# Four samples through eight layers: the loop over pairs of samples written out as two streams of two samples

## The chip, the cores and the metric

One NeuronCore of one Trainium2 chip runs the whole kernel. The metric is the device time of one launch in microseconds (us), the median of several runs. Engines are named as in the profile: PE (TensorE matmuls), PEld (its weight loads), DVE (VectorE), ACT (ScalarE), POOL (GpSimd), SP (SyncE, which issues most DMAs). Each engine takes its instructions strictly in program order, and engines meet only at semaphores.

## What is computed

The reference takes a tensor of 4 x 512 x 128 numbers (four samples of 512 tokens, 128 features) through eight layers, each with a layer norm ahead of it and a residual add behind it. In order, with the names used below:

- **ssd**: a state space layer with 16 heads. Projection to 1024 channels, causal convolution over 4 taps, SiLU, a linear recurrence over 512 tokens with 64 states, a gate, a norm and a projection back.
- **ffn**: a feed-forward layer that mixes each token with the token before it.
- **mamba**: a selective scan over 256 channels and 16 states, with its own norm inside.
- **gelu**: a mixture of 8 experts (top 2, computed densely, weighted afterwards) with GELU.
- **attn**: linear attention with 16 heads of width 8.
- **tern**: a feed-forward layer of five products with ternary weights.
- **scan**: a second scan, with 16 states.
- **silu**: a second mixture of 8 experts with gate, up and down products and SiLU.

Samples do not depend on each other; the layers of one sample depend on each other strictly.

## The kernel before

**Storage.** A sample is held as X, 128 tokens on partitions by 4 chunks by 128 features. All weights lie in SBUF except the experts', which are streamed through `expert_ring` with RING = 3 slots, 512 KB an expert for gelu and 768 KB for silu. There are two sets of working tiles (`BIG1`, `BIG2`, `MT`, `KEY`, `UP`, `CV` and so on) and two halves of PSUM, four banks each: one set for stream 0 and one for stream 1. One tile is shared by both streams: `PARTS`, the split query, key and value of attn. The attn of stream 1 may fill it only when the last product of stream 0 that reads it is done (`act.wait_ge(a_r[0], a_r.at(0, -1))`, line 780).

**Streams and turns.** Each engine has one Python generator per layer (`state_space`, `feed_forward`, `mamba`, `experts_gelu`, `attention`, `ternary`, `last_scan`, `experts_silu`), which yields at points where the engine may go over to the other stream. `whole` chains the eight layers of one sample; `walk` builds two such chains and takes steps from them in an order written out by hand in `RUNS`: one list of run lengths for each engine, alternately for stream 0 and stream 1. So the order in which an engine's two streams interleave is fixed when the program is built, and an engine that waits for a step of one stream does not take the other's.

**Pairs.** The program of each engine is a hardware loop of two passes (`Fori(0, 4 // NS)`). A pass takes two samples, one in each stream, through all eight layers. At its end the engines meet (`end_of_pair`): each drains and counts up `arrived`; SP stores the two samples, waits for the stores and for all four engines, clears every semaphore of the body and lets the engines go again (lines 483 to 505). In the next pass SP first loads the two X and then the first three experts.

```python
with sp.Fori(0, 4 // NS) as i:
    for s in STREAMS:
        sp.dma_start(X[s][:], x_d[i * NS + s]).then_inc(x_in[s], 16)
    ...
    sp.wait_ge(stored, 16 * NS)
    sp.wait_ge(arrived, 4)
    ...
```

**Lines that matter below.** In mamba the four DVE operations of one of 16 rounds are line 1131 (input times B), line 1139 (two scans, one per 128 channels) and line 1149 (state times C); POOL does lines 559 and 547 beside them, ACT lines 730 and 737, PE lines 1550 and 1533. The experts' up products are lines 1612 (gelu) and 1632 (silu), their down products run through the helper of line 1369, and line 1216 adds the weighted result to X. The rounds of attn are lines 1265, 1268 and 1275 on DVE and 1661 on PE. The large products of tern are line 1691, those ahead of them line 1680. Line 1336 ends scan. Line 973 is a residual add.

Of the kernel before, what the change touches and what calls it, by code (L numbers as in the profile page):

```python
# [22 lines left out]
U32 = mybir.dt.uint32  # L23
# [8 lines left out]
NS = 2  # L32
PAD = 3
# [41 lines left out]
for _k, _w in CCOLS:  # L75
# [14 lines left out]
RING = 3  # L90
# [13 lines left out]
    "act": [  # L104
# [6 lines left out]
    "dve": [  # L111
# [35 lines left out]
def expert_loads():  # L147

    met = [0] * NS
    order = []  # L150
    for s in turns("loads"):
        order.append((met[s] // NE, s, met[s] % NE))
        met[s] += 1
    return order


def network(nc, x_d, w_d, p_d, c_d, sel_d, a_d, e1_d, e3_d, r8_d, out_d, layers=NLAYERS):
# [8 lines left out]
    with ctx:  # L166
# [9 lines left out]
        X = [sb(f"x{s}", [P, NC, P]) for s in range(NS)]  # L176
        XT = [sb(f"xT{s}", [P, PAD + T]) for s in range(NS)]
        BIG1 = [sb(f"big1_{s}", [P, 8, T]) for s in range(NS)]
        BIG2 = [sb(f"big2_{s}", [P, 4, T]) for s in range(NS)]
        MT = [sb(f"mt{s}", [P, NMT]) for s in range(NS)]  # L180
        KEY = [sb(f"key{s}", [P, NKEY]) for s in range(NS)]
        XN = [KEY[s][:, 0:T].rearrange("p (c n) -> p c n", c=NC) for s in range(NS)]
        PARTS = sb("qkv_parts", [P, 2, 3, T], F32R)
        QSPL = [sb(f"q128_{s}", [96, T]) for s in range(NS)]
        Q128 = [q[0:N0, :] for q in QSPL]
        BT = [sb(f"bT{s}", [N0, T]) for s in range(NS)]
        UP = [sb(f"up{s}", [P, 2, PAD + T]) for s in range(NS)]
# [15 lines left out]
        stat = [sb(f"stat{s}", [P, NC, 2, 6]) for s in range(NS)]  # L203
        mv = [sb(f"mv{s}", [P, NC, 2]) for s in range(NS)]
        ve = [sb(f"ve{s}", [P, NC]) for s in range(NS)]
        rstd = [sb(f"rstd{s}", [P, NC]) for s in range(NS)]
# [3 lines left out]
        negr = [sb(f"negr{s}", [N3, 8]) for s in range(NS)]  # L210
        lg = [sb(f"lg{s}", [P, 4, NC, NE]) for s in range(NS)]
        top = [sb(f"top{s}", [P, NC, 8]) for s in range(NS)]
        topi = [sb(f"topi{s}", [P, NC, 8], U32) for s in range(NS)]
        topf = [sb(f"topf{s}", [P, NC, 8]) for s in range(NS)]
        cmb = [sb(f"cmb{s}", [P, NC, NE]) for s in range(NS)]
        cmbT = [BT[s][0:NE, :] for s in range(NS)]
        sm4 = [sb(f"sm4_{s}", [P, 4, NC]) for s in range(NS)]
# [9 lines left out]
        arrived = sem("arrived")  # L227
# [5 lines left out]
        body_sems = []  # L233

        def body_sem(name):
            body_sems.append(sem(name))
            return body_sems[-1]

        x_in = [body_sem(f"x_in{s}") for s in range(NS)]
        ring_in = [body_sem(f"ring_in{i}") for i in range(RING)]  # L240
        dve_own = body_sem("dve_own")
        act_own = body_sem("act_own")

        g_dma, g_row, g_ps, g_sum = (body_sem(f"g_{n}") for n in ("dma", "row", "ps", "sum"))


        stage_sems = {(e, n, s): body_sem(f"{e}_stage{n}_stream{s}")
                      for e, m in (("pe", 9), ("act", 7), ("dve", 9), ("pool", 4)) for n in range(m) for s in range(NS)}
# [198 lines left out]
        def end_of_pair(eng, name):  # L447
            eng.drain().then_inc(arrived, 1)
            eng.wait_ge(go[name], 1)
            eng.sem_clear(go[name])  # L450
# [1401 lines left out]
```

## Time and profile before

| | |
|---|---|
| runs of the kernel | 1715.9, 1718.95 and 1725.7 us, median 1718.95 |
| span of the profiled execution | 1720.2 us |
| instructions | 16059 |
| PE busy | 1389.9 us, 81% of the span |
| DVE busy | 1005.5 us, 58% |
| ACT busy | 661.1 us, 38% |
| POOL busy | 240.7 us, 14% |
| DMA | 54.62 MB, 32 GB/s over the span |

The span runs from the first to the last instruction; it is 1.2 us above the median of the runs, so spans and times can be read against each other directly. The two passes are copies of each other: every marker of the second stands 850.0 us behind the same marker of the first (the first line 1131 at 204.7 and 1054.7 us). Stages can therefore be read from the first pass alone. In the tables of the trace PEclk is the granted clock of TensorE as a share of full speed; a matmul record's end is modelled, so a sum of busy time counts overlaps once.

### The profile page before, as it was taken

How to read it: one execution, taken by the hardware profiler on the slowest of the kernel's cores; microseconds unless marked ns; L12 is line 12 of the kernel's file. 1: busy time of each engine (PE TensorE's matmuls, PEld its weight loads, DVE VectorE, ACT ScalarE, POOL GpSimd, SP SyncE). 2: the span in 40 equal slices, each digit the busy share in tenths (PEclk: the TensorE clock that was granted, in tenths of full speed). 3: DMA queues.
4: the chain of work that ended last, by engine and by line, in shares of the span. 5: the costliest groups of instructions: out<-in, count | busy, mean ns of one | idle time of the engine just before them, and what ended most of it. 6: DMA issues, size and time to landing. Idle time of an engine off the chain costs nothing. (4 is left out here: it accounts for less than half of the span.)

```text
span 1720.2 us, 16059 instructions
## 1 busy us (share of the span) xinstructions
PE 1389.9 (81%) x5628; PEld 817.5 (48%) x5628; DVE 1005.5 (58%) x2001; ACT 661.1 (38%) x1024; POOL 240.7 (14%) x192
## 2 busy tenths in 40 slices
PE   1977654479999998999948875545799999989997
PEld 1435321136665554666624452112466655546665
DVE  4576799975464535353327668999554554353543
ACT  2433564335434354232224325633353333542321
POOL 1100135621000000000020002365210000000000
PEclk9989766669999998999979896656799999989999
DMA  6000000001111000112110000000011110002121
GB/s 268 1 0 1 1 0 0 1 0 62 62 37 55 0 1 0 53 58 77 59 58 1 1 1 1 0 0 0 15 59 61 43 37 0 1 0 73 59 76 44
DMA packets 13455, 54.62 MB, mean 32 GB/s; under 512 B 1320, under 2 KB 3496, under 8 KB 12976
## 3 DMA queue, kind: packets, MB, share of 16 engines
q1 hardware_dynamic: 12784, 48.55, 8.1%
q10 hardware_dynamic: 576, 4.87, 0.7%
q8 instruction: 52, 0.85, 0.2%
q14 instruction: 43, 0.35, 0.1%
HBM read 52.37 MB, written 1.05 MB: 31 GB/s over the span
## 5 line engine op out<-in xcount | busy, mean ns | idle before, releaser
L1369 PEld LDWEIGHTS ps<-expert_ring,big 128*128 128x128 f32 x2048 | 238.4, 192 | 28.7 <-issue 25.4
L1369 PE MATMUL ps<-expert_ring,big 128*128 128x128 f32 x2048 | 239.1, 275 | 2.4 <-DVE x L1216 2.4
L1632 PE MATMUL ps<-xT,expert_ring 128*128 128x512 f32 x512 | 236.6, 612 | 2.3 <-ACT cv L771 1.3
L513 POOL TENSOR_TENSOR rstd<-ve,nhalf 128x4 f32<-128x4 f32 x44 | 45.2, 1027 | 1071.9 <-DVE ve L933 930.0
L1139 DVE TENSOR_TENSOR_SCAN up<-cv,big 128x512 f32<-128x512 f32 x128 | 181.8, 1464 | 7.6 <-ACT cv L737 7.0
L1216 DVE SCALAR_TENSOR_TENSOR x<-ps,cmb,x 128x128 f32<-128x128 f32 x256 | 72.0, 344 | 192.5 <-PE ps L1369 189.2
L1550 PE MATMUL ps<-q,row_pick 96*128 96x512 bf16 x128 | 67.0, 551 | 145.5 <-DVE big L1149 110.2
L771 ACT ACTIVATE cv<-ps,params 128x512 f32<-128x512 f32 x128 | 87.5, 686 | 242.2 <-PE ps L1632 242.2
L1239 DVE SCALAR_TENSOR_TENSOR big<-ps,params,cv 128x512 f32<-128x512 f32 x128 | 95.5, 750 | 127.5 <-PE ps L1632 112.0
L1632 PEld LDWEIGHTS ps<-xT,expert_ring 128*128 128x128 f32 x512 | 96.2, 195 | 115.5 <-issue 105.0
L758 ACT ACTIVATE big<-ps,params 128x512 f32<-128x512 f32 x128 | 86.1, 686 | 125.2 <-PE ps L1612 124.7
L559 POOL TENSOR_TENSOR big<-big,mt 128x512 f32<-128x512 f32 x64 | 95.4, 1491 | 255.4 <-DVE up L1139 144.1
L1612 PE MATMUL ps<-xT,expert_ring 128*128 128x512 f32 x256 | 126.1, 623 | 0.0
L1550 PEld LDWEIGHTS ps<-q,row_pick 96*128 96x128 bf16 x128 | 15.3, 120 | 221.7 <-DVE big L1149 154.5
L1691 PE MATMUL ps<-big,weights 128*128 128x512 f32 x256 | 117.3, 593 | 0.7 <-DVE x L1216 0.7
L1533 PE MATMUL ps<-big,consts 128*128 128x512 f32 x128 | 104.5, 917 | 5.0 <-DVE big L1149 5.0
L1369 PE MATMUL ps<-weights,big 128*128 128x128 f32 x608 | 86.5, 304 | 13.9 <-DVE big L1290 5.1
L737 ACT ACTIVATE cv<-big,nega 128x512 f32<-128x512 f32 x128 | 87.3, 716 | 21.8 <-DVE up L1139 21.4
L1369 PEld LDWEIGHTS ps<-weights,big 128*128 128x128 f32 x608 | 82.4, 217 | 26.2 <-DVE big L1290 6.8
L730 ACT ACTIVATE mt<-ps 128x512 f32<-128x512 f32 x64 | 37.2, 594 | 138.0 <-PE ps L1550 137.8
L547 POOL TENSOR_TENSOR mt<-mt,big 128x512 f32<-128x512 f32 x60 | 85.7, 1431 | 17.9 <-DVE big L1149 16.9
L1421 PE MATMUL ps<-big,mt 128*128 128x512 f32 x160 | 74.1, 620 | 4.1 <-ACT big L639 4.1
(230 smaller groups left out, 1952.7 us busy)
## 6 DMA issues: line engine op xcount, KB each, us to landing
expert_ring<-in_e_dram SPq DMA_DIRECT2D x32, 768.0 KB, 4.3
expert_ring<-in_e_dram SPq DMA_DIRECT2D x32, 512.0 KB, 3.3
weights<-in_w_dram ACTq DMA_DIRECT2D x1, 3072.0 KB, 12.7
weights<-in_w_dram SPq DMA_DIRECT2D x1, 1600.0 KB, 12.7
big<-in_sel_dram SPq DMA_DIRECT2D x1, 1024.0 KB, 7.0
x<-in_x_dram SPq DMA_DIRECT2D x4, 256.0 KB, 7.7
out_dram<-x SPq DMA_DIRECT2D x4, 256.0 KB, 3.7
big<-in_c_dram SPq DMA_DIRECT2D x1, 1008.0 KB, 9.3
```

Source lines behind the costliest of these rows:

```text
L547: pool.tensor_tensor(total, total, BIG2[s][:, 3, :], ALU.add).then_inc(m_acc[s], 1)
L559: pool.tensor_tensor(BIG2[s][:, 1, :], BIG1[s][:, 3, :], MT[s][:, 0:T], ALU.mult).then_inc(m_d1[s], 1)
L737: act.activation(CV[s][:, j, :], BIG1[s][:, j, :], ACT.Exp, scale=nega[:, j * NM + n:j * NM + n + 1]).then_inc(m_da[s], 1)
L758: act.activation(BIG1[s][:, 4 * (e % 2) + k, :], bank(s, k % 3), ACT.Gelu, bias=pr("mb1", 4 * e + k)).then_inc(g.act[s], 1)
L771: act.activation(CV[s][:, k % 2, :], bank(s, (8 * e + 2 * k) % 3), ACT.Silu, bias=pr("bg", 4 * e + k)).then_inc(g.act[s], 1)
L1139: dve.tensor_tensor_scan(UP[s][:, j, PAD:PAD + T], CV[s][:, j, :], BIG2[s][:, j, :], 0.0, ALU.mult, ALU.add).then_inc(m_scan[s], 1)
L1239: dve.scalar_tensor_tensor(BIG1[s][:, 4 * (e % 2) + k, :], bank(s, (8 * e + 2 * k + 1) % 3), pr("bu", 4 * e + k), CV[s][:, k % 2, :], ALU. ...
L1369: last = pe.matmul(bank4(s, k)[:, c, :], lhs(b, c), rhs(b), start=(b == 0), stop=(b == blocks - 1))
L1533: pe.matmul(bank(s, 0), ident, BIG2[s][:, 2, :], start=(n == 0), stop=(n == NM - 1))\
L1612: pe.matmul(bank(s, k % 3), ring[:, slot, k * P:(k + 1) * P], XT[s][:, PAD:PAD + T], start=True, stop=True).then_inc(g.up[s], 1)
L1632: pe.matmul(bank(s, b % 3), ring[:, slot, r * T + k * P:r * T + (k + 1) * P], XT[s][:, PAD:PAD + T], start=True, stop=True).then_inc(g.up[ ...
L1691: last = pe.matmul(bank(s, j), w(name, (4 * b + j) * P, P), BIG1[s][:, src + b, :], start=(b == 0), stop=(b == 3))
```

## The change

The hardware loop is gone. There are four samples (`NB = 4`), each with an X tile of its own; stream 0 takes samples 0 and then 2, stream 1 takes samples 1 and then 3, one behind the other in one chain of sixteen layers (`whole` now loops over `range(s, NB, NS)`). Working tiles and PSUM halves stay per stream. `end_of_pair` with its drain, its clearing of semaphores and its meeting is removed; semaphores count on through both samples of a stream (`Signal.at` adds a whole round's count for the second one). SP loads all four X at the start, streams the experts of all four samples through a ring of RING = 4 slots, and stores the four results at the end. The general form of ssd, which this input does not take, is unrolled over two rounds behind its one branch. `RUNS` has new lists, twice as long; each turn in them goes to the stream that has come less far.

```diff
-RING = 3
+RING = 4
...
 RUNS = {
     "pe": [
-        1, 1, 1, 1, 1, 1, 8, 1, 3, 2, 1, 1, 1, 1, 2, 2, 1, 1, 1, 1, 1, 2, 1, 1, 2, 1, 1, 1, 1, 1, 1,
...
+        1, 1, 1, 1, 1, 1, 2, 2, 1, 1, 1, 1, 1, 1, 1, 1, 1, 1, 1, 1, 2, 2, 1, 1, 1, 1, 2, 2, 2, 2, 2, 2, 2,
...
+        10, 1, 13, 1, 21, 2, 1, 7, 1, 2, 1, 5, 2, 5, 1, 7, 1, 2, 1, 1, 1, 2, 1, 1, 1, 6, 1, 1, 87, 2, 2, 135],
...
     "loads": [
-        8, 8, 8, 8],
+        2, 2, 1, 1, 1, 1, 1, 1, 1, 1, 1, 1, 1, 1, 8, 8, 8, 8, 8, 8],
...
-        X = [sb(f"x{s}", [P, NC, P]) for s in range(NS)]
+        X = [sb(f"x{i}", [P, NC, P]) for i in range(NB)]
-        BIG1 = [sb(f"big1_{s}", [P, 8, T]) for s in range(NS)]
+        BIG1 = [sb(f"big1_{s}", [P, 8, T]) for s in range(NS)] * ROUNDS
...
         def whole(programs, s):
-            for program in programs:
-                yield from program(s)
+            for i in range(s, NB, NS):
+                for program in programs:
+                    yield from program(i)
...
-            with sp.Fori(0, 4 // NS) as i:
-                for s in STREAMS:
-                    sp.dma_start(X[s][:], x_d[i * NS + s]).then_inc(x_in[s], 16)
+            for i in range(NB):
+                sp.dma_start(X[i][:], x_d[i]).then_inc(x_in[i], 16)
...
-                sp.wait_ge(stored, 16 * NS)
-                sp.wait_ge(arrived, 4)
-                sp.sem_clear(arrived)
-                sp.sem_clear(stored)
-                for x in body_sems:
-                    sp.sem_clear(x)
-                sp.drain()
-                for e in ("pe", "act", "dve", "pool"):
-                    sp.sem_inc(go[e], 1)
+            for i in range(NB):
+                sp.wait_ge(x_done[layers - 1][i], x_done[layers - 1].at(i, -1))
+                sp.dma_start(out_d[i], X[i][:]).then_inc(stored, 16)
+            sp.wait_ge(stored, 16 * NB)
...
                     if s and k == 0:
-                        act.wait_ge(a_r[0], a_r.at(0, -1))
+                        act.wait_ge(a_r[s - 1], a_r.at(s - 1, -1))
...
-            with pe.Fori(0, 4 // NS):
-                with pe.If(alike == 0):
-                    first_block_general(pe, "pe", state_space(True))
-                walk("pe", [state_space(False), feed_forward, mamba, experts_gelu, attention, ternary, last_scan,
-                      experts_silu])
-                end_of_pair(pe, "pe")
+            with pe.If(alike == 0):
+                first_block_general(pe, "pe", state_space(True))
+            walk("pe", [state_space(False), feed_forward, mamba, experts_gelu, attention, ternary, last_scan,
+                         experts_silu])
```

The order in which PE takes its turns, read off the lists against the number of turns that each layer has on PE (ssd 73, ffn 5, mamba 70, gelu 60, attn 35, tern 45, scan 8, silu 92). "a | b" means that turns of both stand interleaved; the number is the sample.

| before, each pass (samples 0 and 1) | after |
|---|---|
| ssd 0 ahead, ssd 1 behind it | ssd 0 and ssd 1 in step, then ffn 0, ffn 1 |
| ffn 0 and the start of mamba 0, between the end of ssd 1 and ffn 1 | mamba 0 and mamba 1, round by round in step |
| mamba 0, mamba 1 some rounds behind | gelu 0 and gelu 1, expert by expert in step |
| gelu 0, with the last rounds of mamba 1 | attn 0 all but alone (32 turns in a row; attn 1 waits for `PARTS`) |
| gelu 1, with all of attn 0 and the first half of tern 0 | tern 0 (34 turns in a row) with the first 3 of 8 rounds of attn 1 |
| attn 1, with the second half of tern 0 | scan 0, with the other 5 rounds of attn 1 and the start of tern 1 |
| tern 1, with scan 0 | silu 0, with tern 1 and scan 1 |
| silu 0, with scan 1 | silu 1, with ssd 2 |
| silu 1 (80 turns in a row) | mamba 2, with ssd 3 and ffn 3 |
| the meeting, then the same again | gelu 2, with mamba 3 |
| | gelu 3, with attn 2 |
| | tern 2, with the start of attn 3; scan 2, with the rounds of attn 3 |
| | silu 2 alone (87 turns in a row, behind the first 8 turns of tern 3) |
| | the rest of tern 3, scan 3 and silu 3, alone (135 turns in a row) |

The lists of DVE, ACT and POOL show the same pairing.

## Rows read from the trace of the kernel before

**Rows 1.** The page: busy time of the engines over the span.
```profile
PE 1389.9 (81%) x5628; PEld 817.5 (48%) x5628; DVE 1005.5 (58%) x2001; ACT 661.1 (38%) x1024; POOL 240.7 (14%) x192
```

**Rows 2.** Busy time by stage: stretch, its length, then each engine's busy time, PEclk, DMA.
```profile
0.00:37.00 37.00, 2.47 (x9) 1.54 (x10) 17.35 (x55) 6.05 (x12) 2.25 (x6) 1.00 0.79 312
37.00:206.00 169.00, 137.16 (x531) 78.98 (x531) 109.63 (x214) 71.17 (x113) 15.46 (x17) 0.89 0.00 1
167.60:204.70 37.10, 27.86 (x127) 17.34 (x125) 23.84 (x66) 21.47 (x30) 3.25 (x3) 0.83 0.00 0
206.00:374.00 168.00, 87.33 (x175) 32.80 (x174) 164.55 (x210) 72.96 (x113) 84.41 (x60) 0.63 0.00 0
374.00:862.40 488.40, 469.62 (x2105) 296.24 (x2104) 216.30 (x534) 182.61 (x282) 18.36 (x17) 0.97 0.12 41
862.40:885.70 23.30, 0.00 (x0) 0.00 (x0) 4.88 (x26) 1.28 (x1) 1.97 (x2) 0.62 0.33 107
1711.00:1720.20 9.20, 0.57 (x6) 0.38 (x4) 1.13 (x4) 0.00 (x0) 0.00 (x0) 0.68 0.10 29
```

**Rows 3.** Timeline at the meeting: start, length, engine, line.
```profile
862.44 1.13 DVE L1216 SCALAR_TENSOR_TENSOR x<-ps,cmb,x 128x128 f32<-128x128 f32 x4 [3.93 <-PE ps L1369]
...
881.78 0.87 DVE L938 BATCH_NORM_STATS2 stat<-x 128x6 f32<-128x128 f32 x4 [18.21 <-issue]
```

**Rows 4.** Busy time in two double rounds of mamba, columns as in rows 2.
```profile
310.30:318.60 8.30, 5.30 (x10) 1.50 (x8) 8.27 (x9) 3.59 (x6) 4.73 (x4) 0.71 0.00 0
318.60:328.80 10.20, 4.48 (x8) 1.69 (x8) 10.20 (x9) 3.97 (x6) 7.02 (x5) 0.67 0.00 1
```

**Rows 5.** Line 1139, the scan: shortest, median and longest duration in ns.
```profile
L1139 DVE TENSOR_TENSOR_SCAN up<-cv,big x128: 1190/1216/2228, 207.4 to 1264.9; 128x512 f32<-128x512 f32 x128
```

**Rows 6.** The chain: an expert's down product, up products of silu, of gelu.
```profile
1549.03 3.57 PE ps L1369 x32
1552.60 6.87 PE ps L1632 x16
...
1276.28 3.44 PE ps L1612 x8
```

**Rows 7.** Timeline of DVE: gelu 1 ends; first round of attn 1; its end.
```profile
539.04 1.13 DVE L1216 SCALAR_TENSOR_TENSOR x<-ps,cmb,x 128x128 f32<-128x128 f32 x4 [5.65 <-PE ps L1369]
...
552.73 0.69 DVE L1265 TENSOR_TENSOR cv<-ps,cv 128x512 f32<-128x512 f32 x1 [2.02 <-ACT cv L787]
...
581.14 0.69 DVE L973 TENSOR_TENSOR x<-x,ps 128x512 f32<-128x512 f32 x1 [1.92 <-PE ps L1369]
```

**Rows 8.** Timeline of DVE: two rounds of mamba 1 beside gelu 0.
```profile
404.27 0.68 DVE L1131 TENSOR_TENSOR big<-ps,big 128x512 f32<-128x512 f32 x1
...
411.37 0.69 DVE L1131 TENSOR_TENSOR big<-ps,big 128x512 f32<-128x512 f32 x1
```

**Rows 9.** Groups: the large products of tern, four samples together.
```profile
L1691 PE MATMUL ps<-big,weights 128*128 128x512 f32 x256 | 117.3, 593 | 0.7 <-DVE x L1216 0.7
```

**Rows 10.** Timeline of scan 0 in the second pass: its start, a run of tern, its end.
```profile
1453.28 0.69 DVE L973 TENSOR_TENSOR x<-x,cv 128x512 f32<-128x512 f32 x1
...
1472.38 14.76 PE L1691 MATMUL ps<-big,weights 128*128 128x512 f32 x34
...
1504.59 1.13 DVE L1336 SCALAR_TENSOR_TENSOR x<-ps,rstd,x 128x128 f32<-128x128 f32 x4 [2.62 <-PE ps L1369]
```

**Rows 11.** Timeline of the second pass: scan 1 ends; routing of silu 1 ends.
```profile
1591.91 0.86 DVE L1336 SCALAR_TENSOR_TENSOR x<-ps,rstd,x 128x128 f32<-128x128 f32 x3
...
1614.85 1.15 PE L1369 MATMUL ps<-rows,bT 8*128 8x128 f32 x8
```

**Rows 12.** Timeline of ACT: a table load between two activations.
```profile
1440.22 0.69 ACT L796 ACTIVATE cv<-ps,params 128x512 f32<-128x512 f32 x1 [0.36 <-PE ps L1680]
1440.92 1.28 ACT L804 ACT_TABLE_LOAD   x1
1442.22 1.26 ACT L804 ACTIVATE big<-ps,params 128x512 f32<-128x512 f32 x2
```

More of the change, by code:

```diff
@@ L32 @@
 NS = 2
+NB = 4
+ROUNDS = NB // NS
 PAD = 3
@@ L151, in expert_loads @@
     for s in turns("loads"):
-        order.append((met[s] // NE, s, met[s] % NE))
+        n = met[s] // NE
+        order.append((n % 2, s + NS * (n // 2), met[s] % NE))
         met[s] += 1
@@ L202, in network @@
         sc = sb("setup_cols", [P, 17])
[L203 to L206, printed above, removed]
+        stat = [sb(f"stat{s}", [P, NC, 2, 6]) for s in range(NS)] * ROUNDS
+        mv = [sb(f"mv{s}", [P, NC, 2]) for s in range(NS)] * ROUNDS
+        ve = [sb(f"ve{s}", [P, NC]) for s in range(NS)] * ROUNDS
+        rstd = [sb(f"rstd{s}", [P, NC]) for s in range(NS)] * ROUNDS
         flag = sb("all_alike", [1, 1], I32)
@@ L209, in network @@
         ones64 = sb("ones64", [N0, P])
[L210 to L217, printed above, removed]
+        negr = [sb(f"negr{s}", [N3, 8]) for s in range(NS)] * ROUNDS
+        lg = [sb(f"lg{s}", [P, 4, NC, NE]) for s in range(NS)] * ROUNDS
+        top = [sb(f"top{s}", [P, NC, 8]) for s in range(NS)] * ROUNDS
+        topi = [sb(f"topi{s}", [P, NC, 8], U32) for s in range(NS)] * ROUNDS
+        topf = [sb(f"topf{s}", [P, NC, 8]) for s in range(NS)] * ROUNDS
+        cmb = [sb(f"cmb{s}", [P, NC, NE]) for s in range(NS)] * ROUNDS
+        cmbT = [BT[s][0:NE, :] for s in range(NB)]
+        sm4 = [sb(f"sm4_{s}", [P, 4, NC]) for s in range(NS)] * ROUNDS
         in_sem = {n: sem(f"in_{n}") for n in ("p", "c", "selr", "sel", "r8", "a")}
@@ L230, in network @@
         stored = sem("stored")
[L233 to L247, printed above, removed]
+        x_in = [sem(f"x_in{i}") for i in range(NB)]
+        ring_in = [sem(f"ring_in{i}") for i in range(RING)]
+        dve_own = sem("dve_own")
+        act_own = sem("act_own")
+        g_dma, g_row, g_ps, g_sum = (sem(f"g_{n}") for n in ("dma", "row", "ps", "sum"))
+        stage_sems = {(e, n, s): sem(f"{e}_stage{n}_stream{s}")
                       for e, m in (("pe", 9), ("act", 7), ("dve", 9), ("pool", 4)) for n in range(m) for s in range(NS)}
@@ L257, in S @@
             nth[engine] = n + 1
-            bases = [raised.get((engine, n), 0)] * NS
-            raised[engine, n] = bases[0] + total
-            return Signal([stage_sems[engine, n, s] for s in range(NS)], bases, total)
+            base = raised.get((engine, n), 0)
+            raised[engine, n] = base + total
+            return Signal([stage_sems[engine, n, s] for s in range(NS)], base, total,
+                          lambda r: (r - general_round[0]) * raised[engine, n])
         class Norm:
@@ L445, in network, with first_block_general @@
         block = ctx.enter_context(nc.Block())
[L447 to L450, printed above, removed]
-        def first_block_general(eng, name, program):
-            for s in STREAMS:
-                for _ in program(s):
-                    pass
-            if name != "pool":
-                eng.drain().then_inc(general_ended, 1)
-                eng.wait_ge(go[name], 1)
-                eng.sem_clear(go[name])
-                return
-            eng.wait_ge(general_ended, 3)
-            eng.sem_clear(general_ended)
-            for x in (*stage_sems.values(), dve_own, act_own, g_dma, g_row, g_ps, g_sum):
-                eng.sem_clear(x)
-            eng.drain()
-            for e in ("pe", "act", "dve"):
-                eng.sem_inc(go[e], 1)
+        def first_block_general(eng, name, program, own=None):
+            for r in range(ROUNDS):
+                general_round[0] = r
+                if own:
+                    own[0] = 0
+                for s in STREAMS:
+                    for _ in program(r * NS + s):
+                        pass
+                if name != "pool":
+                    eng.drain().then_inc(general_ended, 1)
+                    eng.wait_ge(go[name], 1)
+                    eng.sem_clear(go[name])
+                    continue
+                eng.wait_ge(general_ended, 3)
+                eng.sem_clear(general_ended)
+                for x in (*stage_sems.values(), dve_own, act_own, g_dma, g_row, g_ps, g_sum):
+                    eng.sem_clear(x)
+                eng.drain()
+                for e in ("pe", "act", "dve"):
+                    eng.sem_inc(go[e], 1)
+            general_round[0] = 0
+            if own:
+                own[0] = 0
         @block.sync
@@ L1341, in _ @@
             alike = dve.value_load(flag[0:1, 0:1], min_val=0, max_val=1)
[L1343 to L1350 removed]
+            with dve.If(alike == 0):
+                first_block_general(dve, "dve", state_space(True), own)
+            walk("dve", [state_space(False), feed_forward, mamba, experts_gelu, attention, ternary, last_scan,
+                         experts_silu])
         @block.tensor
```

102 lines of the change are left out of this document (41 added, 61 removed), and 63 rows, old and new, of the table RUNS.

## The prediction

> **What bounds the kernel now.** I read the engines' busy times first. PE is busy for 81% of the span and no other engine for more than 58% [rows 1], but that is a mean over unlike stages, so I then cut the first pass into stages [rows 2]. From 374 to 862 us PE is busy 469.6 of 488.4 us (96%, clock 0.97): both experts' layers, attn, tern and scan are bound by PE, because something of the other sample always stands beside a chain that waits. From 206 to 374 us it is DVE that is full, 164.6 of 168 us, with PE at half and at clock 0.63: the rounds of mamba. From 37 to 206 us neither is full (PE 137, DVE 110 of 169): the two ssd. Between the passes lie 23.3 us without a matmul. The timeline says why: DVE ends the last sum at 863.6 and starts the next sample at 881.8 [rows 3], 18.2 us for stores, clearing and loads, and the rest is the first norm and transposes.
>
> So 850 us of a pass are about 169 of mixed work, 168 under DVE, 488 under PE and 23 of nothing. The question is what each of these becomes when the turns change.
>
> **The change, part by part.** The lists fix which work can lie beside which, so I add up stages, each at the engine or chain that limits it. All sums are against the span of the profiled execution, 1720.2 us, which is 1.2 above the median.
>
> *Removed.* The meeting: 23.3 us [rows 2, 3], on the path once. *Moved, at next to nothing:* SP now issues four X loads and four expert loads instead of two and three ahead of the first norm's work; DMA is busy 0.79 in the first 37 us [rows 2], so this costs 0 to 3 us, and I take 0, since samples 0 and 1 still come first. Stores of samples 0 and 1 now stand behind all expert loads on SP's queue; nobody waits for them before the end. RING 4 hides a load further ahead; PE at 96% shows that three slots sufficed. The wait for `PARTS` is the old one, with samples 2 and 3 added.
>
> *Stages of the new order*, as the end of each in us from the start:
>
> (a) Start 37 [rows 2]. ssd 0, 1 and ffn 0, 1 in step: before, 169 us to the end of ffn 1, with some 10 us of PE and of DVE work of mamba 0 in it (estimate, from the busy times of 167.6 to 204.7). Bounds 127 (the rest of PE's 137 back to back) and 169; I take 145, nearer the middle, as both samples now end together. End 182.
>
> (b) mamba 0 and 1 in step. Front: 37 us before from the end of ffn 0 to the first round [rows 2]; with the second sample's share of DVE, 45. Rounds: a double round took 8.3 and 10.2 us [rows 4]; 16 at the mean, 9.25, are 148 (bounds 133 and 163). Tail 8 (estimate). Together 201, end 383. PE idles here, and gelu 0 no longer stands beside the last rounds of mamba 1, as it did.
>
> (c) gelu 0 and 1. An expert is 3.44 of up and 3.57 of down products on PE [rows 6], so 16 are 112 us. Ahead of them norm and routing of both samples come at the same time; one took 23 us from the end of scan 1 to its last product beside silu 0 [rows 11]. I take 18 where it stands alone and 22 for two in step (bounds 12 and 30). With 5 for the end: 139, end 522.
>
> (d) attn 0. Before, it lay wholly beside gelu 1 and cost nothing. Now attn 1 must wait for `PARTS` and no other work has a turn. attn 1, beside tern 0, took from the end of gelu 1 at 540.2 to its own last add at 581.8 [rows 7]: 42 us, of which PE needs some 25. End 564.
>
> (e) tern 0: 29 us of large products a sample [rows 9], 19 for its norm, first and last products and waits (estimate); 48, end 612. Three of the eight rounds of attn 1 fit beside it.
>
> (f) scan 0: 52.4 us from 1453.3 to 1505.7, with a run of 14.8 us of tern in PE's queue, of which some 4 stood in the way [rows 10]; I take 48. Beside it 5 rounds of attn 1 and the start of tern 1. Then the routing of silu 0, 18. End 678.
>
> (g) silu 0: 8 experts of 6.87 + 3.57 [rows 6] are 83.5 us, with 25 left of tern 1 and 18 of scan 1 (estimates); 126.5 at 97% are 130. End 808.
>
> (h) silu 1 with ssd 2: PE 88 + 53 at 97%, and 8 for both beginnings: 153, end 961. This is the gain: before, silu 1 stood alone and ssd had no PE-bound layer beside it.
>
> (i) mamba 2 with ssd 3, ffn 2, ffn 3 and the front of mamba 3. All want DVE: fronts 47, 16 rounds of 4.63 are 74, other DVE work 63 (43 of ssd, 7 of ffn, 13 of mamba 3), tail 8. 192, end 1153.
>
> (j) gelu 2 with mamba 3. One stream's rounds now depend on ACT, which serves GELU and EXP in turn. Beside gelu 0 a round took 7.1 us [rows 8]; DVE alone would need 4.6. The new lists mix the two more evenly, so I take 6: 96 and 9 for the ends, 105 (bounds 83 and 123). End 1258. Here a rule bears. The row shows a table load of 1.28 us that begins where the activation before it ends, and the next activation begins 0.02 us behind it [rows 12]. The Trainium skill (ScalarE: Activation LUTs, What ACT_TABLE_LOAD costs) puts 2.66 us on each switch to another set, 1.38 of it a drain. By that, 16 switches here (two for every two rounds) would make (j) 22 us longer and the sum 1772. I keep the row.
>
> (k) gelu 3 with attn 2: PE 61 + 25, and 6 for the beginning: 92, end 1350.
>
> (l) tern 2 (48), scan 2 with the rounds of attn 3 (48), routing of silu 2 (18): end 1464.
>
> (m) silu 2, 87 turns in a row: 88, end 1552.
>
> (n) What is left of tern 3 (38), scan 3 alone (45), routing (18), silu 3 (88), the end as before (9 [rows 2]). Before, scan 1 and tern 1 lay beside the other sample's work; now sample 3 has no partner. End **1750**.
>
> The balance against 1720: the meeting (23) and ssd 2 beside silu 1 (some 50 with the second pass's slow start) are gained; attn 0 (some 20 of idle PE), scan 0 and two routings in step (some 25) and the lonely end of sample 3 (some 50) are lost. Time less 1.2: **1749 us**, 1.7% slower.
>
> **The rivals.**
>
> *DVE is packed better* (the other side). If ssd, ffn and mamba in step keep DVE at 95% instead of my 83%, its 288 us of work from 37 us to the end of mamba 1 (110 + 165 [rows 2] and some 14 behind 374) take 303, not 346; and in (i) and (j) 262 us (43 of ssd, 14 of ffn, 188 of mamba, 17 of gelu, from the same stretches) take 276, not 297. That gives 1750 - 64, so **1686**. For it: 98% in the stretch from 206 to 374 [rows 2]. Against it: 110 of 169 ahead of it, where chains decide. It wins from the point where (b) ends before 355 us.
>
> *Work decides, not order.* Each stage before was bound by PE or DVE, and if idle gaps move but don't grow, only the meeting goes: **1697**. Against it: attn 0 and sample 3's end have no second stream in the lists.
>
> *Scans meet POOL more often.* A scan takes 1.22 us at the median and up to 2.23 [rows 5]. The double round of 8.3 us plus 1.0 for each of its four scans is 12.3: 16 x 3.05 more in (b), **1799**. For it: POOL was busy 7.0 us in the slow double round and 4.7 in the fast one [rows 4]. Against it: both rows are already of two streams in mamba. The Trainium skill (SBUF — State Buffer, Who interferes with whom) has VectorE instructions with two SBUF inputs and a GpSimd instruction that reads SBUF exclude each other for a whole instruction. Rows 4 agree with it in direction: the double round with more POOL work is the longer one.
>
> The order itself can't fail to be what it says: each engine follows its list.
>
> **How the numbers follow.** Something below 0.5% can't be told from no change here. My forecast has 0.67, better packing 0.12, work alone 0.08, slow scans 0.13. The forecast's own errors (ends of a, c, f, i, j at their bounds, partly together) are some 30 us either way, so 0.12 of its weight lies within 0.5% of 1719 and nearly all the rest above. Faster 0.20, same 0.12, slower 0.68. The range, 1690 to 1800, takes in half of the packed case, the work case and the slow scans.
>
> **What would show it.** No gap without matmuls in the middle; gelu 0 and 1 starting at 383 with DVE full before; a stretch of some 40 us with PE half busy behind gelu (attn 0); PE at 95% or more in (g) and (h); from 961 to 1258 DVE near 90% and PE near 60%; at the end PE half idle for 45 us and then a lone silu of some 88. I am wrong if mamba 1 ends before 355, if (i) and (j) take under 275, or if line 1139's median is near 2.2.

## The result and the profile after

The unrolled kernel took 1770.1 us (median of four runs, 1768.4 to 1770.5) where the kernel before took 1717.7 on the same chip: a ratio of 1.0296, 95% interval 1.0274 to 1.0317, so it is slower by 3%. The forecast was 1749 with a range of 1690 to 1800. The profiled execution spans 1768.6 us.

First the page of the changed kernel, its row of busy times:

```profile
PE 1421.3 (80%) x5628; PEld 843.5 (48%) x5628; DVE 995.1 (56%) x2001; ACT 681.4 (39%) x1036; POOL 244.1 (14%) x192
```

The shares look as before [rows 1]; with as many matmuls, PE is busy 31 us longer and, with the longer span, idle 17 us more. Whether the new order is good can't be read from this row; the stages tell it. Busy time by stage of the changed kernel, columns as in rows 2 (stretch, length, PE, PEld, DVE, ACT, POOL, PEclk, DMA share, GB/s), ends cut as the prediction's steps (a) to (n) are:

```profile
37.00:191.00 154.00, 127.89 (x510) 74.92 (x508) 96.41 (x185) 56.57 (x92) 13.81 (x15) 0.91 0.00 1
191.00:386.00 195.00, 106.92 (x200) 39.71 (x200) 182.02 (x227) 84.92 (x132) 104.73 (x66) 0.66 0.00 0
...
400.00:520.00 120.00, 116.24 (x625) 81.23 (x624) 18.51 (x66) 44.35 (x66) 0.00 (x0) 0.95 0.21 66
520.00:564.50 44.50, 36.16 (x136) 21.17 (x134) 38.43 (x76) 10.50 (x18) 2.01 (x2) 0.96 0.11 37
564.50:612.00 47.50, 45.39 (x140) 23.43 (x140) 14.40 (x28) 12.44 (x18) 1.01 (x1) 1.00 0.00 1
612.00:676.00 64.00, 53.62 (x203) 33.12 (x202) 35.86 (x110) 29.56 (x52) 4.03 (x4) 0.87 0.00 1
676.00:807.00 131.00, 127.01 (x539) 78.06 (x538) 45.62 (x97) 61.61 (x88) 2.01 (x2) 0.96 0.13 43
807.00:828.00 21.00, 14.96 (x61) 9.06 (x60) 12.81 (x65) 5.76 (x8) 6.00 (x7) 0.67 0.11 37
828.00:961.50 133.50, 127.72 (x535) 75.50 (x534) 68.39 (x118) 44.19 (x70) 1.01 (x1) 0.96 0.10 32
961.50:1166.00 204.50, 137.12 (x470) 73.78 (x469) 166.92 (x286) 99.62 (x140) 53.53 (x44) 0.76 0.02 5
1166.00:1287.00 121.00, 97.58 (x428) 61.79 (x428) 98.72 (x155) 80.77 (x110) 42.03 (x33) 0.85 0.11 35
1287.00:1375.00 88.00, 79.77 (x377) 54.20 (x377) 40.31 (x101) 31.39 (x48) 1.03 (x1) 0.91 0.13 42
...
1494.80:1575.00 80.20, 80.20 (x354) 49.39 (x354) 31.56 (x58) 21.99 (x32) 0.00 (x0) 1.00 0.18 60
1575.00:1614.00 39.00, 36.62 (x133) 19.81 (x131) 4.50 (x12) 7.47 (x10) 0.00 (x0) 1.00 0.13 41
1614.00:1661.50 47.50, 27.25 (x100) 18.21 (x100) 12.40 (x35) 16.31 (x34) 2.01 (x2) 0.71 0.00 0
1661.50:1678.00 16.50, 6.09 (x25) 4.70 (x25) 7.03 (x43) 2.70 (x4) 1.01 (x1) 0.57 0.00 1
1678.00:1768.60 90.60, 85.49 (x384) 53.45 (x384) 33.73 (x65) 21.98 (x32) 0.00 (x0) 0.98 0.15 47
```

How to read it: go down the PE column against the length. In the kernel before there are 488 us in one piece with PE at 96% [rows 2]; here that piece is broken, by a stretch of DVE (191 to 386), by chains that little covers (612 to 676, 807 to 828, 1614 to 1678) and by 325 us from 961.5 to 1287 in which neither engine is full. The meeting is gone: beside silu 1 (828 to 961.5) PE already works on ssd 2. But the last sample walks alone from 1575 on.

The stage ends against the forecast, in us:

| step | forecast | measured |
|---|---|---|
| (a) ssd and ffn 0, 1 | 182 | 191 |
| (b) mamba 0, 1 | 383 | 386 |
| (c) gelu 0, 1 | 522 | 520 |
| (d) attn 0 | 564 | 564.5 |
| (e) tern 0 | 612 | 612 |
| (f) scan 0, routing | 678 | 676 |
| (g) silu 0 | 808 | 807 |
| (h) silu 1 with ssd 2 | 961 | 961.5 |
| (i) mamba 2 with ssd 3 | 1153 | 1166 |
| (j) gelu 2 with mamba 3 | 1258 | 1287 |
| (k) gelu 3 with attn 2 | 1350 | 1375 |
| (l) tern 2, scan 2, routing | 1464 | 1494.8 |
| (m) silu 2 | 1552 | 1575 |
| (n) rest of sample 3, end | 1750 | 1768.6 |

Up to (h) every end is within 9 us, and (h) itself within 1. That it is so close is in part luck: (a) took 9 us more than forecast, (b) 6 and (c) 5 less. Then (i) is 12.5 us longer than forecast and (j) 16; the steps behind them give 10 back between them, and 18.6 remain at the end.

### The profile page after: what moved, and what is told of

The parts are those of the page before. It is cut to its first block and busy times, and to the rows that moved or that the text cites. A ratio compares the mean times of both kernels' runs of the same rounds, so it can differ in the third digit from the quotient of the medians.

```text
span 1768.6 us, 15870 instructions
## 1 busy us (share of the span) xinstructions
PE 1421.3 (80%) x5628; PEld 843.5 (48%) x5628; DVE 995.1 (56%) x2001; ACT 681.4 (39%) x1036; POOL 244.1 (14%) x192
## 5 line engine op out<-in xcount | busy, mean ns | idle before, releaser
L1143 DVE TENSOR_TENSOR_SCAN up<-cv,big 128x512 f32<-128x512 f32 x128 | 174.6, 1410 | 8.0 <-ACT cv L745 7.2
L1550 PE MATMUL ps<-q,row_pick 96*128 96x512 bf16 x128 | 61.9, 511 | 115.8 <-DVE big L1153 84.4
L1533 PE MATMUL ps<-big,consts 128*128 128x512 f32 x128 | 99.1, 871 | 4.5 <-DVE big L1153 4.5
L1369 PE MATMUL ps<-weights,big 128*128 128x128 f32 x608 | 81.7, 294 | 14.9 <-DVE big L1166 7.5
L557 POOL TENSOR_TENSOR mt<-mt,big 128x512 f32<-128x512 f32 x60 | 89.6, 1504 | 26.0 <-DVE big L1153 25.9
L1369 PEld LDWEIGHTS ps<-weights,big 128*128 128x128 f32 x608 | 77.6, 206 | 27.2 <-DVE big L1166 10.6
L631 ACT ACTIVATE xT<-ps 128x512 f32<-128x512 f32 x28 | 16.7, 596 | 163.1 <-PE ps L1360 163.1
## 6 DMA issues: line engine op xcount, KB each, us to landing
x<-in_x_dram SPq DMA_DIRECT2D x4, 256.0 KB, 12.5
```

Source lines behind the costliest of these rows:

```text
L557: pool.tensor_tensor(total, total, BIG2[s][:, 3, :], ALU.add).then_inc(m_acc[s], 1)
L1143: dve.tensor_tensor_scan(UP[s][:, j, PAD:PAD + T], CV[s][:, j, :], BIG2[s][:, j, :], 0.0, ALU.mult, ALU.add).then_inc(m_scan[s], 1)
L1369: last = pe.matmul(bank4(s, k)[:, c, :], lhs(b, c), rhs(b), start=(b == 0), stop=(b == blocks - 1))
L1533: pe.matmul(bank(s, 0), ident, BIG2[s][:, 2, :], start=(n == 0), stop=(n == NM - 1))\
```

## The experiments

Three questions were open. Does unrolling itself cost anything, or is it the order alone? Where in the order does the time go: the first pair in step, the second pair, the joint, the lonely end, ACT's tables? And does an order exist that beats both kernels? Every run keeps the unrolled program; only the lists change, but for the two runs where it is said. Each ratio is to the kernel before on the same chip.

### The old order in the new program

```diff
-        1, 1, 1, 1, 1, 1, 2, 2, 1, 1, 1, 1, 1, 1, 1, 1, 1, 1, 1, 1, 2, 2, 1, 1, 1, 1, 2, 2, 2, 2, 2, 2, 2,
...
+        1, 1, 1, 1, 1, 1, 8, 1, 3, 2, 1, 1, 1, 1, 2, 2, 1, 1, 1, 1, 1, 2, 1, 1, 2, 1, 1, 1, 1, 1, 1,
...
```

(PE's list; ACT's, DVE's, POOL's and the loads are replaced likewise, each by its list of before, followed by the same list without each stream's first turn, the prelude.)

> The unrolled program, but each engine's list is the list of before, twice over: samples 0 and 1 in the old order, then samples 2 and 3 in the old order, with no meeting between. Theory (the order makes the loss; unrolling only takes the meeting away): 1717.7 less the 18.2 to 23.3 us of the meeting, so 1694 to 1700 us, no stretch without a matmul between the pairs, and each pair's stages as long as before. Rival (unrolling costs something of its own, in the start, the queues or the longer program): 1715 us or more, with stages that are longer than the same ones of before.

Measured: 1698.8 us, ratio 0.988 (0.9857 to 0.9902). The theory holds: unrolling costs nothing and gives back most of the meeting. The stages keep their lengths; silu 0's first product is at 675 us. Timeline of PE in this run where the pairs meet:

```profile
860.35 3.84 PE L1370 MATMUL ps<-expert_ring,big 128*128 128x128 f32 x32 [1.22 <-DVE x L1221]
869.22 2.36 PE L1361 MATMUL ps<-consts,cv 128*128 128x128 f32 x8 [5.03 <-DVE cv L949]
```

Where before PE had no matmul for 23.3 us [rows 2], it now waits 1.2 us for the last expert and 5.0 us for one norm. So the order of the change costs 1770.1 - 1698.8 = 71.3 us, and unrolling with the old lists would have been a gain.

### Which pair, and what the joint is worth

Two more runs take one half of each order. In the first, all turns of samples 0 and 1 come in the order of the change and then samples 2 and 3 in the old one; in the second it is the other way round.

```diff
-        10, 1, 13, 1, 21, 2, 1, 7, 1, 2, 1, 5, 2, 5, 1, 7, 1, 2, 1, 1, 1, 2, 1, 1, 1, 6, 1, 1, 87, 2, 2, 135],
+        13, 1, 32, 1, 6, 1, 9, 1, 2, 3, 2, 3, 3, 1, 1, 2, 1, 80],
```

(The end of PE's list, which is now the end of the list before; its first part keeps the turns of samples 0 and 1 as they follow each other in the change.)

> Samples 0 and 1 in the order of the change, without any turn of samples 2 and 3 among theirs; then samples 2 and 3 in the order of before. Theory: the first pair in step ends at 961 less the 37 us that ssd 2 took beside silu 1, some 925 us, and the old order of a pair without meeting adds 1720 - 887 = 833: about 1757 us. So the first pair's order loses some 60 us against a run with the old order in both pairs. Rival (the first pair in step costs little, the loss is in the second pair): 1715 us or less.

```diff
-        1, 1, 1, 1, 1, 1, 2, 2, 1, 1, 1, 1, 1, 1, 1, 1, 1, 1, 1, 1, 2, 2, 1, 1, 1, 1, 2, 2, 2, 2, 2, 2, 2,
+        1, 1, 1, 1, 1, 1, 8, 1, 3, 2, 1, 1, 1, 1, 2, 2, 1, 1, 1, 1, 1, 2, 1, 1, 2, 1, 1, 1, 1, 1, 1,
```

(The start of PE's list; its end is that of the change.)

> Samples 0 and 1 in the order of before; then samples 2 and 3 in the order of the change, with nothing of the first pair beside ssd 2. Theory: the first pair ends at about 862, ssd 2 alone takes some 100 (one ssd took 104 us before, with part of another beside it), and from there on it is the 807 us from 961 to the end: about 1766 us. Then the four orders together give what ssd 2 beside silu 1 is worth: this run plus the one with the second pair old, less the one with both old, less the changed kernel, some 55 us. Rival (the second pair's order costs little by itself): 1720 us or less.

Measured: 1742.4 us, ratio 1.0143 (1.0116 to 1.0169), with the first pair in step; 1764.7, ratio 1.0274 (1.0256 to 1.0292), with the second pair in the new order. Against 1698.8 with both pairs old, the first pair's order costs 43.6 us and the second's 65.9. Both rivals fall. The second theory's 1766 came out, the first one's 1757 was 15 us too much. Together these are 109.5, yet the changed kernel loses only 71.3: the difference, 38 us, is what ssd 2 beside silu 1 is worth (55 was expected). Two rows tell what it is made of, the first from the run with the first pair in step, the second from the run with the second pair new, columns as above:

```profile
823.00:903.00 80.00, 80.00 (x333) 47.86 (x333) 31.47 (x57) 21.99 (x32) 0.00 (x0) 0.97 0.16 53
```

```profile
846.00:1015.00 169.00, 114.65 (x409) 63.84 (x407) 83.27 (x182) 53.08 (x83) 14.71 (x16) 0.77 0.02 7
```

A silu alone takes 80 us with PE never idle; with ssd 2 beside it 133.5 (the stretch 828 to 961.5 of the changed kernel). Where no silu lies beside them, ssd 2 and the front of mamba 2 (with the first products of ssd 3, from 974 us on) keep PE busy 114.65 of 169 us. So ssd 2 makes silu 1's stretch some 53 us longer, and with the 38 that remain it shortens what follows by some 90. None of these is good to better than 10 us: the same first pair, in the old order, ends its last up product at 846 us in one of these runs and at 856 in another.

Where does the first pair lose? Sample 0 reaches silu 0 at the same time in either order, 675 or 676 us. The same two stretches, of the old order and then of the run with the first pair in step:

```profile
37.00:375.00 338.00, 229.78 (x699) 115.11 (x699) 273.26 (x425) 141.99 (x223) 97.97 (x74) 0.73 0.00 0
375.00:675.00 300.00, 284.12 (x1245) 178.68 (x1245) 140.06 (x351) 130.31 (x199) 17.85 (x16) 0.96 0.10 32
```

```profile
37.00:375.00 338.00, 227.32 (x674) 110.33 (x674) 268.67 (x389) 141.81 (x224) 116.02 (x79) 0.77 0.00 0
375.00:675.00 300.00, 266.38 (x1161) 170.50 (x1160) 126.89 (x363) 99.63 (x158) 10.71 (x11) 0.92 0.10 32
```

In step, PE issued 1835 matmuls where the old order issued 1944, in 20 us less of busy time. They are sample 1's: when silu 0 begins it has 20 of the 64 large products of tern behind it in step, and had all of them and the first product of scan in the old order. The last up product of its silu ends at 902 us instead of 856. How the 43.6 us divide among attn, scan and the routings was not tried.

The second pair's loss was split in the traces alone. From the last up product of gelu 3 to the end, the old order and then the new:

```profile
1352.00:1697.00 345.00, 327.88 (x1391) 199.53 (x1390) 146.68 (x364) 121.90 (x193) 8.06 (x8) 0.96 0.11 36
```

```profile
1362.00:1757.00 395.00, 343.13 (x1401) 211.75 (x1400) 149.74 (x378) 110.94 (x182) 9.08 (x9) 0.92 0.10 31
```

This is 50 us of it; 35 are idle PE (52 against 17), and the other 15 are nearly the same number of matmuls that take longer at a granted clock of 0.92 instead of 0.96.

### The lonely end

```diff
-        10, 1, 13, 1, 21, 2, 1, 7, 1, 2, 1, 5, 2, 5, 1, 7, 1, 2, 1, 1, 1, 2, 1, 1, 1, 6, 1, 1, 87, 2, 2, 135],
+        2, 10, 1, 13, 1, 21, 2, 1, 7, 1, 2, 1, 5, 2, 5, 1, 7, 1, 2, 1, 1, 1, 2, 1, 1, 1, 6, 1, 3, 3,
+        34, 2, 1, 9, 1, 2, 1, 5, 2, 4, 1, 3, 1, 2, 1, 2, 1, 55, 2, 2, 90],
```

(The end of PE's list, where 1, 1, 87, 2, 2, 135 becomes 3, 3, 34 and so on; those of ACT and DVE are changed to match. All before is the order of the change.)

> The changed kernel's order up to the last turns of tern 3; from there the turns of sample 3 (rest of tern 3, scan 3) are dealt out among the experts of silu 2 instead of behind them. Theory (the lonely end of sample 3 costs what its chains leave idle): silu 2, rest of tern 3 and scan 3 took 80 + 39 + 47.5 us one behind the other; silu 0 with rest of tern 1 and scan 1 took 131 for the same work, so 36 less: about 1734 us. Rival (PE has the products to do in any case, the order of the end matters little): 1765 us or more.

Measured: 1742.5 us, ratio 1.0145 (1.0119 to 1.017), so 27.6 less than the changed kernel, where 36 were expected. The theory holds in direction and most of the size. Busy time by stage of this run:

```profile
1494.80:1600.00 105.20, 97.28 (x365) 56.50 (x365) 32.05 (x80) 39.62 (x64) 3.02 (x3) 0.92 0.06 17
1600.00:1640.00 40.00, 40.00 (x190) 25.56 (x189) 15.39 (x28) 10.32 (x15) 0.00 (x0) 1.00 0.21 76
1640.00:1660.00 20.00, 17.05 (x73) 10.92 (x72) 9.59 (x42) 6.51 (x9) 0.00 (x0) 0.83 0.26 79
```

silu 2 with the rest of tern 3 and scan 3 ends at some 1640 us, 145 after 1495; I had put 131 by the like stretch of the first pair. The last 40 of these are experts alone, for scan 3 was done at 1589 and silu 3's routing still stood behind silu 2 in the lists: its first products come at 1641 us. So the end costs at least 27.6, and a list that brings the routing forward would save somewhat more.

### ACT's tables

```diff
-                        act.activation(BIG1[s][:, 4 * (e % 2) + k, :], bank(s, k % 3), ACT.Gelu,
+                        act.activation(BIG1[s][:, 4 * (e % 2) + k, :], bank(s, k % 3), ACT.Relu,
```

> The changed kernel with RELU in the place of GELU in the experts of the two gelu layers of each sample (the one part of the computation that changes). ACT then has no table to load for these experts, and none to load again for the next EXP of mamba 3: between 1166 and 1287 us, where gelu 2 lies beside mamba 3, 17 loads of 1.28 us, 21.8 us of ACT's 80.8, go away. Theory (ACT's tables lengthen this stretch by what DVE waits for ACT there: 6.2 us ahead of scans and 5.4 ahead of the first sums): 6 to 12 us less, so 1758 to 1764. Rival one (each load is on the path, as ACT is what paces the rounds): 22 us less, about 1748, or by 2.66 us a switch 45 less, about 1725. Rival two (DVE's own turns pace the rounds): 1768 to 1772.

Measured: 1763.4 us (six runs, 1760.5 to 1767.8), ratio 1.0262 (1.0236 to 1.0288): 6.7 us less than the changed kernel. First, what a round looks like in the changed kernel. Timeline of ACT beside mamba 3:

```profile
1220.47 1.32 ACT L745 ACTIVATE cv<-big,nega 128x512 f32<-128x512 f32 x2
...
1221.82 1.28 ACT L766 ACT_TABLE_LOAD   x1
...
1223.11 1.84 ACT L766 ACTIVATE big<-ps,params 128x512 f32<-128x512 f32 x3
...
1226.04 1.28 ACT L745 ACT_TABLE_LOAD   x1
...
1227.33 1.33 ACT L745 ACTIVATE cv<-big,nega 128x512 f32<-128x512 f32 x2
```

Every change between EXP and GELU is a load of 1.28 us, and the next activation starts 0.01 us behind it. Then two groups, DVE's scan and ACT's copy of the picked rows, in the same stretch (1166 to 1287 us of the changed kernel, then 1161 to 1282 of this run); the last column is idle time ahead of them and what ended it:

```profile
L1143 DVE TENSOR_TENSOR_SCAN up<-cv,big 128x512 f32<-128x512 f32 x32 | 45.1, 1446 | 6.6 <-ACT cv L745 6.2
...
L738 ACT ACTIVATE mt<-ps 128x512 f32<-128x512 f32 x16 | 9.6, 599 | 12.6 <-PE ps L1550 12.6
```

```profile
L1143 DVE TENSOR_TENSOR_SCAN up<-cv,big 128x512 f32<-128x512 f32 x32 | 45.8, 1467 | 1.9 <-ACT cv L745 1.4
...
L738 ACT ACTIVATE mt<-ps 128x512 f32<-128x512 f32 x16 | 9.6, 598 | 28.2 <-PE ps L1550 28.2
```

What DVE waited for EXP falls from 6.2 to 1.4 us, and the rounds of mamba 3 from 90.7 to 86.9 us (from the first round's first sum to the last's). But of the 21.8 us that ACT got free, 15.6 became a longer wait for PE (12.6 to 28.2). So 17 loads, 21.8 us of ACT's time, were worth some 4 us in the stretch and 6.7 in the medians. The latter is in part chance: the profiled execution of this run was already 4.8 us ahead at the first sum of mamba 0 (218.0 for 222.8 us), before any GELU, and 8.7 at its end. So the medians lie at the lower end of the theory's 6 to 12, and the traces below it. The rival by which each load is on the path falls: most loads lie where ACT would have waited for PE. The other rival, no gain at all, is not ruled out by the times, since the intervals of the two ratios overlap (that of the changed kernel begins at 1.0274); what speaks against it is the shorter wait for EXP. The Trainium skill (ScalarE: Activation LUTs, What ACT_TABLE_LOAD costs) has 2.66 us per switch, of which 1.38 is a drain. No such gap follows a load in these rows, and the 45 us that this would make of 17 switches did not come.

### A staggered order

The last lists keep stream 1 a layer or more behind stream 0 through all four samples, and put the ssd and mamba of sample 2 beside the tern, scan and silu of sample 1.

```diff
-        1, 1, 1, 1, 1, 1, 2, 2, 1, 1, 1, 1, 1, 1, 1, 1, 1, 1, 1, 1, 2, 2, 1, 1, 1, 1, 2, 2, 2, 2, 2, 2, 2,
...
+        1, 1, 1, 1, 1, 1, 8, 1, 4, 4, 2, 3, 2, 2, 2, 2, 5, 3, 2, 1, 2, 2, 3, 2, 3, 1, 6, 2, 21, 1,
...
```

(PE's list; all lists are new. First expert products of gelu 0 to 3 come at 322, 499, 1071 and 1315 us; scans 0 to 3 end at 565, 820, 1314 and 1524.)

> The unrolled program with a third set of lists: stream 1 is kept about a layer or more behind stream 0 through all four samples, so that a chain of the one lies beside products of the other, and samples 2 and 3 follow without a meeting (ssd 2 beside silu 1, scan 3 and tern 3 beside silu 2). Theory (a stream a layer behind fills PE where two in step leave it idle, and the joint of the pairs is worth 38 us on top): the 1698.8 of the old order twice less about 38: 1660, between 1640 and 1680. Rival (the stagger and the joint exclude each other: what is filled at the joint is missing later): 1695 or more.

> As the run before, with lists that differ in how far stream 1 lags layer by layer. Theory: within 15 us of it, as what matters is that the two are a layer apart, and not by which turns. Rival (the turns themselves decide): more than 25 us away from it.

Measured: 1648.1 us, ratio 0.9593 (0.9567 to 0.9618), and 1651.0, ratio 0.9599 (0.957 to 0.9629). Both times are within what was expected: they beat the changed kernel by 122 and 119 us and the kernel before by 4%. How the first theory came to its 1660 is another matter, which the next run settles. The page of the first, busy times:

```profile
PE 1372.7 (83%) x5628; PEld 817.6 (50%) x5628; DVE 1001.9 (61%) x2001; ACT 744.9 (45%) x1086; POOL 225.5 (14%) x192
```

With the same 5628 matmuls PE is busy 48.6 us less than in the changed kernel (mean granted clock 0.900 instead of 0.872) and idle 76 us less.

Is it the better order inside each pair, or the joint? The same lists with the joint cut:

```diff
-        1, 1, 1, 1, 1, 1, 2, 1, 2, 1, 28, 1, 2, 1, 2, 18, 1, 7, 1, 7, 3, 2, 2, 1, 1, 2, 19, 1, 2, 1,
-        13, 1, 1, 15, 1, 7, 1, 8, 1, 5, 2, 5],
+        1, 1, 1, 1, 1, 1, 2, 1, 2, 1, 28, 1, 2, 1, 2, 18, 1, 7, 1, 7, 3, 5, 22, 1, 2, 1, 13, 1, 1,
+        15, 1, 7, 1, 8, 1, 5, 2, 5],
```

(POOL's list, the shortest: 2, 2, 1, 1, 2, 19 become 5, 22, so that no turn of sample 2 comes before the last of sample 1. The other lists are sorted in the same way.)

> The staggered lists of the run at 1648 us, with the joint cut: on each engine all turns of samples 0 and 1 first, in the same order among themselves, then all of samples 2 and 3, in theirs; still no stores, clearing or loads between. Theory (a stagger pays at the joint most of all, since stream 1 ends alone and stream 0 begins alone wherever pairs are kept apart): silu 1 lay beside ssd 2, ffn 2 and mamba 2, so more goes than the 38 us that the joint was worth to the changed kernel: 1648 + 38 to 80, 1686 to 1728 us. Rival (the better order inside a pair made the gain, the joint is worth little): under 1670.

Measured: 1778.4 us, ratio 1.0364 (1.0328 to 1.04). The direction is the theory's, the size is far beyond its 38 to 80: the joint is worth 130 us to these lists. The rival falls. So does the sum of the theory before, 1698.8 less 38: without the joint these lists take 1778 and not 1699, and the joint is worth 130 and not 38. That the two came to about the same was luck. Busy time of the cut run by stage (sample 1 alone ahead of its silu, its silu, then sample 2 alone), and then what lies around sample 1's silu in the uncut one:

```profile
697.00:801.00 104.00, 71.37 (x283) 45.54 (x282) 23.92 (x89) 25.41 (x47) 3.02 (x3) 0.79 0.05 16
801.00:880.00 79.00, 79.00 (x323) 46.68 (x322) 30.72 (x56) 21.90 (x32) 0.00 (x0) 0.97 0.17 54
880.00:1040.00 160.00, 94.40 (x343) 52.36 (x341) 69.11 (x150) 43.08 (x66) 9.04 (x10) 0.77 0.02 7
```

```profile
697.00:833.00 136.00, 115.05 (x499) 70.68 (x498) 64.77 (x165) 60.98 (x97) 9.03 (x10) 0.91 0.04 12
836.00:939.00 103.00, 98.19 (x394) 55.03 (x394) 80.75 (x142) 71.49 (x93) 19.41 (x17) 1.00 0.13 41
```

The cut run has PE idle 98 of 264 us where one sample is alone; the uncut one has ssd 2 and the first rounds of mamba 2 in these places. So a lag as long as this pays, in these runs, only where the next sample is there to fill it, and that is what unrolling is good for. The old lists, with their shorter lag, were not run with a joint.

### The fourth ring slot

```diff
-RING = 4
+RING = 3
```

(In the run with the old order twice, since two samples in step hold more slots at once.)

> The old order twice over without a meeting, as in the run at 1698.8 us, with a ring of three expert buffers instead of four. Theory (a transfer has landed long before it is wanted with three slots too): the same time, 1696 to 1702 us. Rival (the fourth slot was part of what unrolling gained there): 1706 or more.

Measured: 1696.6 us, ratio 0.9885 (0.985 to 0.992), against 1698.8 with four: no difference. With the new lists three slots were not tried.

## Why the prediction was right, point by point

**The direction and the balance.** The forecast came from adding up stages, each at the engine or chain that limits it, and most of the signs that it named are there: no gap in the middle; DVE at 93% from 191 to 386 us and gelu's experts behind it at 401; PE at 97% in (g) and, from 828 us on, at 96% in (h) (92% with the 21 us ahead of that); scan 3 with PE at 57% of 47.5 us and then a lone silu with the end, 90.6 us. Two are not: PE was not half idle in attn 0, and the shares of DVE and PE in (i) and (j) came out otherwise. The loss itself is 52 us where 30 were forecast.

**The rivals.** *DVE packed better* needed (b) to end before 355; it ended at 386. *Work decides, not order* falls by the run with the old lists: 1698.8 us is just about what it gave (1697) for unrolling without a loss by order, but the order cost 71. *Scans meet POOL more often* falls too, by the scan's own row (shortest, median and longest duration in ns):

```profile
L1143 DVE TENSOR_TENSOR_SCAN up<-cv,big x128: 1190/1212/2220, 234.1 to 1272.1; 128x512 f32<-128x512 f32 x128
```

The median is 1212 ns where it was 1216 [rows 5], though POOL was busy 104.7 of 195 us in (b). Nor is the mean of (b) alone any longer (count, busy time in us and mean in ns, 191 to 386 us); it was 1485 from 206 to 374 us before:

```profile
L1143 DVE TENSOR_TENSOR_SCAN up<-cv,big 128x512 f32<-128x512 f32 x64 | 88.2, 1436 | 0.0
```

The Trainium skill's rule (SBUF — State Buffer, Who interferes with whom) is not refuted by that: the long scans are still there, but mamba in step made them no more frequent than two mamba streams had before. Whether POOL makes them long, no run here shows.

**What was mis-sized: (i).** I had 192 for mamba 2 with ssd 3, and it took 204.5. DVE's work came to 166.9 us, so the 192 left 25 for its waits, and they were 37.6. Busy time ahead of the first round of mamba 2 and in its rounds:

```profile
961.50:1024.80 63.30, 45.90 (x186) 27.07 (x185) 39.75 (x105) 28.52 (x42) 8.62 (x9) 0.79 0.06 17
1024.80:1149.20 124.40, 79.44 (x253) 41.42 (x254) 112.20 (x157) 65.50 (x90) 43.65 (x34) 0.73 0.00 0
```

So 23.6 of the 37.6 us of waits lie ahead of the rounds and 12.2 in them. As in (j), it is the ends that were put too short: I had 47 for the fronts and 8 for the tail, and 63.3 us passed ahead of the rounds, with some of ssd 3's work in them, and 16.8 behind. The longest waits of DVE in (i), line waited for, us in total, times and longest:

```profile
DVE big L997 <- PE ps L1421: 7.7, 6, 2.5
DVE big L1129 <- ACT cv L732: 5.2, 1, 5.2
```

The first is ssd 3 waiting for its own products, the second the front of a layer. In the middle of its rounds mamba 2 was also held up by the other stream. Timeline of the changed kernel at such a place, PE, DVE and ACT:

```profile
1081.58 1.02 PE L1533 MATMUL ps<-big,consts 128*128 128x512 f32 x2
...
1082.28 4.84 DVE L1063 BATCH_NORM_STATS2 stat<-big 128x6 f32<-128x512 f32 x8
1082.85 0.60 ACT L738 ACTIVATE mt<-ps 128x512 f32<-128x512 f32 x1 [7.79 <-PE ps L1550]
...
1087.80 1.22 DVE L1153 TENSOR_TENSOR big<-up,ps 128x1024 f32<-128x1024 f32 x1
...
1089.08 0.61 PE L1550 MATMUL ps<-q,row_pick 96*128 96x512 bf16 x1 [6.26 <-DVE big L1153]
```

The product that line 1153 needs is there at 1082.6, but DVE gives 4.84 us to ssd 3's statistics and comes to it at 1087.8: a round of mamba 2 is a chain over four engines, and here one block of the other stream on DVE leaves PE waiting for 6.3 us. How much of (i) such places make was not tried.

**What was mis-sized: (j).** The rounds were right: 6 us each, 96, and they took 90.7 and the last one's rest. The 9 us "for the ends" were too few. Busy time of the changed kernel ahead of, in and behind the rounds of mamba 3:

```profile
1149.20:1179.60 30.40, 19.16 (x51) 9.23 (x49) 22.41 (x43) 16.16 (x22) 2.97 (x3) 0.67 0.00 0
1179.60:1270.30 90.70, 79.53 (x354) 49.17 (x355) 79.89 (x113) 69.85 (x97) 37.24 (x30) 0.91 0.11 35
1270.30:1287.00 16.70, 10.67 (x58) 8.67 (x57) 11.40 (x26) 0.36 (x1) 3.08 (x3) 0.84 0.21 64
```

From 1166 to the first round are 13.6 us, behind the last first sum 16.7: 30 together, with the rest of the last round. At both ends one chain runs alone. I had said DVE near 90% and PE near 60% from 961 to 1258; up to 1287 they are 82% and 72%.

**The balance.** Its terms come to a loss of 22 us, while the stages come to 30, so it was never the same sum. Four runs give its terms anew, the third of them as a difference (the changed kernel measured +52):

| term | balance | runs |
|---|---|---|
| the meeting | -23 | -17.8 |
| first pair in step (attn 0, scan 0, routings) | +45 | +43.6 |
| ssd 2 beside silu 1 | -50 | -38 |
| second pair (the lonely end of sample 3) | +50 | +65.9 |
| together | +22 | +54 |

The last two terms were the wrong ones. By the traces 50 of the 65.9 lie behind gelu 3. The end gave back 27.6 of these when it was dealt out, not yet in the best way; where the others go was not tried. The other 16 lie ahead of that, where the balance had put nothing. The agreement in the second row is luck as far as is known: its 45 held 20 of idle PE for attn 0, and that was 8.3. PE was busy 36.2 of 44.5 us there, since gelu 1's last products, attn 1's first products and 10 of the 48 matmuls of its rounds lay in the stretch as well. And the loss is in another place: not sample 0 is later, sample 1 is.

**Terms that held.** The meeting, 23.3, in the main: by the run with the old order 17.8 against the kernel before of the same chip (1716.6), as a new front of 5.0 stays; RING at nothing, in the old order; and no extra for ACT's tables.

## What to carry to other kernels

Two streams fill each other best where they are in different layers: in step, both want DVE in mamba and both have a chain to wait for at the same time (the experts of gelu, where PE was busy 116 of 120 us in step, are the exception). In these runs a lag of a layer or more paid with the next sample there to fill it at both ends, and not without: the old lists unrolled gained 1.2%, a long lag with the joint cut lost 3.6%, both together gained 4%. How long the lag should be is open. And a balance by stages finds the sign, but the ends of each stage, where one chain runs alone, have to be put in from a row as well.

## What was not expected of the hardware

Seventeen table loads of 1.28 us, in the rounds of mamba 3 beside gelu 2, cost some 4 us there and at most 7 in all: the wait for PE's product took most of them in. The same 5628 matmuls were busy for 1372.7 us in the staggered order and 1421.3 in step. Some of that is chance, since the old order without a meeting had 1399.2 and 1384.9 in its two profiled executions (four and three ring slots), at times 2 us apart. The granted clock was 0.900 and 0.872 in the mean. In step it was 0.66 from 191 to 386 us and 0.76 from 961.5 to 1166, means between the levels of 1.2 and 2.4 GHz, where PE was busy 55% and 67% of the time, and 0.95 to 1.00 in gelu 0 and 1, tern 0 and the four silu. So in these traces an order that leaves PE waiting also pays in the products that it then has.
